# Vision tower on one core: feed-forward placed unit by unit, single-bank hand-offs, and an output stage on VectorE alone

## The chip, the cores and the metric

The kernel runs on one core of one Trainium2 chip. The metric is device time in microseconds (us) for one execution; lower is better. The engines are TensorE (PE in the profile; PEld is its weight load), VectorE (DVE), ScalarE (ACT), GpSimd (POOL) and SyncE (SP, which here only issues DMAs).

## The reference, cut to what matters

Sixteen images of 784 tokens and 64 channels pass a patch embedding, three graph layers, a four-layer state-space mixer, and at the end a feed-forward layer that is applied to the top-scored half of the tokens only:

```python
h = tok(x)                                    # embedding, 3 graph layers, output matrix
h = h + attn(_layernorm(h))                   # state-space layers, ends with  h @ Wout.T + bout
# feed-forward, on xn = _layernorm(h):
weights = (einsum('bsd,do->bso', xn, wr) + br)[..., 0]
_, idx = top_k(weights, s // 2)
sel_idx = idx[:, :s // 2 - 1]
sel = take_along_axis(xn, sel_idx)
y = gelu(sel @ w1 + b1) @ w2 + b2             # 64 -> 256 -> 64
y = y * weights[sel_idx]
h = h + (zeros.at[sel_idx].set(y) + xn)
```

The kernel computes `y` for every token and multiplies by a per-token weight `WM`, which is zero for tokens that were not selected.

## The kernel before, in words

One program, all fp32, with a hand-written instruction order on each engine and semaphores between them. The 16 images are eight pairs `g` (two images share the 128 partitions); pairs 0 to 3 are half `h`=0, pairs 4 to 7 half 1. Tokens are cut into `NT`=7 tiles of `TT`=112. `T` holds the normalized activations and later the feed-forward output, `RES` the residual; both are views of the tile `BIG`. `UC` is the channel-major copy. PSUM is `PS`, eight banks. A normalization is written `norm(q, h)`, the transposition of its result to `UC` is `transposes(q+1, h)`; `(5, 1)` therefore feeds the last projection of half 1 and `(6, h)` feeds the feed-forward of half h.

The change is in the last quarter, behind the last mixer step. There the engines do this:

- PE runs `transposes(6, 0)`, then the feed-forward of half 0, which `up` and `down` make. `up(g, q)` is two matmuls of 392 columns into two of the banks 0 to 3; ScalarE applies the GELU (`mlp_gelu`) into `HID`. `down(g, s)` is the second matrix for four tiles (s=0) or three (s=1) into bank 4 or 5, four matmuls a tile; ScalarE copies it to `T` (`y_out`, L1037), and GpSimd adds the bias b2 (`b2_added`, L1158). Each fp32 matmul of the code is two in the profile.
- Half 1 is meanwhile behind: VectorE finishes its mixer norm (L1387), PE makes all of `transposes(5, 1)` (L706, two banks in turn, copied out by ScalarE at L959), then `project(1, k)` (L801), VectorE adds the projection to `RES` (L1434), makes its statistics (L1343, L1350, L1335) and the last norm (L1358 to L1387). Between the projections PE has feed-forward parts of pairs 2 and 3 (`pair(2, k-1)`, `down(3, k-5)`).
- After `transposes(6, 1)` PE computes the router scores (L908). VectorE finds the threshold in 11 rounds: each counts over the scores (L1458), PE sums the counts with `radix(r)` (L831), VectorE updates the threshold (L1470 to L1457). Between two rounds PE has one part of a pair of half 1. Behind them come `masks` (L838, 21 matmuls of 16 columns), `ranks` (L845 to L850), and VectorE makes `WM` (L1489 to L1491).
- Output: VectorE multiplies pair g by `WM` (`weighted`, L1507). It adds `RES` itself for odd pairs (L1513); GpSimd adds it for even pairs (L1182), behind all eight `b2_added` in its queue. SyncE waits for pairs in order and issues two DMAs each (L506).

The piece of code that sets PE's order between the rounds:

```python
for g in range(HP, NP):
    for part in range(4):
        if r < len(RADIX):
            radix(r)
        elif r == len(RADIX):
            masks()
        elif r == len(RADIX) + 1:
            ranks()
        pair(g, part)
        r += 1
```

Of the kernel before, what the change touches and what calls it, by code (L numbers as in the profile page):

```python
# [46 lines left out]
YB0 = 4  # L47
# [5 lines left out]
STEPS = 2 * NL  # L53
ORDER = {(4, 1): (5, 0), (5, 0): (4, 1)}
# [3 lines left out]
PROJECT = [0, 0, 0, 0, 0, 0, 4, 7]  # L58
EVICT = [2, 2, 2, 4, 7, 7, 7, 7]
# [13 lines left out]
def tower(nc, x, w_embed, b_embed, w_gcn, b_gcn, w_tok, b_tok, edges, w_in, b_in, w_out, b_out,  # L73
# [3 lines left out]
    with ctx:  # L77
# [171 lines left out]
        y_w = sem("y_w")  # L249
        o_done = sem("o_done")  # L250
        o_late = sem("o_late")
# [155 lines left out]

        def by_dve(r, h):

            return 2 <= r and (r, h) <= (NL + 1, 0)  # L410
# [53 lines left out]
        def _(sp):  # L464
# [46 lines left out]
        def _(pe):  # L511
# [178 lines left out]
            def transposes(r, h, k0=0, k1=NT):  # L690
                for k in range(k0, k1):
# [5 lines left out]
                    b = 2  # L697
                    if r >= 5 and h == 1:
                        b = 6
                        pe.wait_ge(w_ev, NT * (r - 4))  # L700
                    if k >= 2:
# [3 lines left out]
                    for g in range(HP):  # L705
                        last = nc.tensor.transpose(PS[:, b + n % 2, TT * g:TT * g + TT],  # L706
# [84 lines left out]
            def project(h, k):  # L791
# [4 lines left out]
                if w >= 2:  # L796
                    pe.wait_ge(w_ev, w - 1)
                if h == 1:
                    all_evicted(pe, 5, h)
                for g in range(HP):  # L800
                    last = mm(PS[0:TT, 6 + w % 2, 128 * g:128 * g + 128], UC[:, HP * h + g, TT * k:TT * k + TT],  # L801
                              WL[:, 2, :], start=True, stop=True)
# [62 lines left out]
            def down(g, s):  # L865
                n = 2 * g + s
                pe.wait_ge(f_ev, 8 * g + 8)
                if n >= 2:
                    pe.wait_ge(y_ev, n - 1)
                for k in range(4 * s, min(4 * s + 4, NT)):  # L870
                    for a in range(2):
                        c0 = 128 * (k - 4 * s) + 64 * a
                        for r in range(2):
                            last = mm(PS[0:TT, YB0 + s, c0:c0 + 64], HID[:, g % 2, 2 * a + r, TT * k:TT * k + TT], W2[:, r, :],  # L874
                                      start=(r == 0), stop=(r == 1))
                last.then_inc(y_mm, 1)


            def pair(g, part):
                if part % 2:  # L880
                    down(g, part // 2)
                elif (g + 1) % HP:
                    up(g + 1, part)
                    up(g + 1, part + 1)
# [27 lines left out]
            r = 0  # L912
            for q in range(4):
                up(HP, q)
            for g in range(HP, NP):
                for part in range(4):
                    if r < len(RADIX):
                        radix(r)
                    elif r == len(RADIX):
                        masks()  # L920
                    elif r == len(RADIX) + 1:
                        ranks()
                    pair(g, part)
                    r += 1
# [3 lines left out]
        def _(act):  # L928
# [25 lines left out]
            def to_uc(r, h, k0=0, k1=NT):  # L954
                for k in range(k0, k1):
                    n = turned(r, h) + k
                    act.wait_ge(tp_mm, n + 1)
                    place, psum = time_order(r, h, k, PS[:, (6 if r >= 5 and h == 1 else 2) + n % 2, :])
# [623 lines left out]
```

## Time and profile before

| | us |
|---|---|
| median of 3 runs | 642.05 (639.87 to 650.37) |
| the profiled execution, its own time | 638.41 |
| its span, first to last instruction | 636.6 |
| PE busy / DVE busy / ACT busy / POOL busy | 519.3 / 438.0 / 266.8 / 162.4 |
| mean granted TensorE clock | 0.891 of full |

The busy times are for the whole program; the change touches only what runs after about 507 us of the span. In the clock's figures 1.00 is 2.4 GHz and 0.50 is 1.2 GHz; a value between them is a stretch with some of each. Durations of matmuls are modelled from their neighbours, so a contiguous run of them is read as a whole.

### The profile page before, as it was taken

The numbers are of one execution on the slowest core, as the hardware profiler recorded it, in microseconds if no ns is written. First come the engines' busy times: TensorE is split into PE (matmuls) and PEld (weight loads), VectorE is DVE, ScalarE is ACT, GpSimd is POOL, SyncE is SP. The second block draws the span as 40 slices with busy tenths as digits, with TensorE's granted clock in tenths as the row PEclk, the third lists the DMA queues.
The fourth block names the chain that finished last, engine by engine and source line by source line (L and its number), as shares of the span: only waits on it lengthen the run. The fifth ranks groups of instructions, "written<-read, shape, count | busy, mean of one in ns | idle before, by whom it ended". The sixth has DMA issues, their size and how long they took to land.

```text
span 636.6 us, 11938 instructions
## 1 busy us (share of the span) xinstructions
PE 519.3 (82%) x4534; PEld 440.4 (69%) x4534; DVE 438.0 (69%) x1435; ACT 266.8 (42%) x753; POOL 162.4 (26%) x140
## 2 busy tenths in 40 slices
PE   2698985999988299699998998998845989699950
PEld 2565555999988288577788787787734769377950
DVE  2346663655658968935888889879699937746391
ACT  3543330131220042248658658757724562344100
POOL 5011104000000500504335335335324300442143
PEclk9989897999997779689999999999996979779655
DMA  8874102300000000000020030000000000000009
GB/s 187 195 167 122 32 1 58 62 1 1 1 1 2 0 1 3 0 1 2 2 52 10 1 56 6 2 14 3 2 1 1 2 0 1 2 2 1 1 6 196
DMA packets 35107, 19.00 MB, mean 30 GB/s; under 512 B 33112, under 2 KB 33560, under 8 KB 35048
## 3 DMA queue, kind: packets, MB, share of 16 engines
q1 hardware_dynamic: 33928, 17.81, 12.9%
q8 instruction: 38, 0.62, 0.4%
q0 software_dynamic: 224, 0.19, 0.2%
q10 hardware_dynamic: 896, 0.20, 0.2%
q14 instruction: 21, 0.17, 0.1%
HBM read 11.32 MB, written 3.21 MB: 23 GB/s over the span
## 4 chain that ended last, share of the span: by engine, by line
PE 60%; DVE 17%; ACT 14%; issue 3%; DMA 2%; POOL 2%; SPq 1%; POOLq 0%; DVEq 0%; ACTq 0%
PE PS L874 8%; PE PS L657 8%; ACT XTB L1003 7%; PE PS L631 7%; PE PS L649 6%; PE PS L733 6%; PE PS L706 4%; ACT UC L959 4%; DVE POS L1343 3%; PE PS L552 3%; PE PS L564 3%; PE PS L862 3%; PE PS L744 3%; PE PS L541 2%; DVE UC L1246 2%
## 5 line engine op out<-in xcount | busy, mean ns | idle before, releaser
L1168 POOL TENSOR_TENSOR BIG<-BIG,XTB 112x512 f32<-112x512 f32 x56 | 71.7, 1281 | 128.1 <-ACT XTB L1003 128.1
L1343 DVE BATCH_NORM_STATS2 POS<-BIG 112x6 f32<-112x64 f32 x672 | 92.8, 210 | 15.6 <-POOL BIG L1168 14.7
L706 PE MATMUL PS<-IDENT,BIG 112*128 112x112 f32 x392 | 61.1, 301 | 44.9 <-DVE BIG L1387 29.6
L1003 ACT ACTIVATE XTB<-PS,ZT 112x64 f32<-112x64 f32 x448 | 96.5, 399 | 2.9 <-PE PS L657 2.5
L706 PEld LDWEIGHTS PS<-IDENT,BIG 112*128 112x128 f32 x392 | 46.7, 162 | 56.8 <-DVE BIG L1387 39.4
L959 ACT COPY UC<-PS 128x448 f32<-128x448 f32 x84 | 55.0, 729 | 63.1 <-PE PS L706 63.1
L657 PE MATMUL PS<-SWD,UC 128*112 128x128 f32 x448 | 68.2, 285 | 1.1 <-ACT XTB L1003 1.1
L948 ACT ACTIVATE UC<-XS,BIAS 128x784 f32<-128x784 f32 x24 | 22.6, 948 | 94.1 <-DVE XS L1308 94.1
L657 PEld LDWEIGHTS PS<-SWD,UC 128*112 128x112 f32 x448 | 53.4, 176 | 8.2 <-ACT XTB L1003 1.7
L874 PEld LDWEIGHTS PS<-R,XS 128*112 128x112 f32 x448 | 54.2, 207 | 2.2 <-issue 1.7
L874 PE MATMUL PS<-R,XS 128*112 128x64 f32 x448 | 55.7, 292 | 0.0
L1128 POOL TENSOR_TENSOR BIG<-BIG,BROW 112x512 f32<-112x512 f32 x14 | 17.2, 1262 | 143.6 <-DVE BIG L1335 143.6
L649 PE MATMUL PS<-BAND,BIG 112*128 112x168 f32 (+2 forms) x384 | 51.7, 297 | 0.0
L649 PEld LDWEIGHTS PS<-BAND,BIG 112*128 112x128 f32 x384 | 51.2, 195 | 0.0
L631 PE MATMUL PS<-WG,UC 128*112 128x128 f32 x336 | 43.8, 290 | 6.5 <-issue 6.5
L631 PEld LDWEIGHTS PS<-WG,UC 128*112 128x112 f32 x336 | 40.8, 186 | 9.8 <-issue 7.2
L733 PE MATMUL PS<-UC,XS 64*92 64x112 f32 x896 | 47.3, 259 | 0.0
L733 PEld LDWEIGHTS PS<-UC,XS 64*92 64x92 f32 x896 | 43.8, 157 | 2.4
L1318 DVE TENSOR_SCALAR BIG<-PS,DG 112x512 f32<-112x512 f32 x42 | 31.5, 750 | 17.2 <-PE PS L631 15.7
L1308 DVE TENSOR_TENSOR XS<-PS,DROW 128x784 f32<-128x784 f32 x24 | 23.3, 973 | 22.4 <-PE PS L649 22.4
L1028 ACT ACTIVATE XS<-PS,BIAS 128x392 f32<-128x392 f32 x64 | 32.2, 596 | 14.9 <-PE PS L862 14.9
L541 PE MATMUL PS<-IDENT,BIG 84*128 84x84 f32 x224 | 24.0, 270 | 15.0 <-ACT BIG L452 11.6
(187 smaller groups left out, 823.4 us busy)
## 6 DMA issues: line engine op xcount, KB each, us to landing
XS<-in_x SPq DMA_DIRECT2D x16, 588.0 KB
XS<-R SPq DMA_DIRECT2D x8, 448.0 KB, 8.0
out<-BIG SPq DMA_DIRECT2D x16, 196.0 KB, 3.7
POS<-in_pos SPq DMA_DIRECT2D x1, 392.0 KB, 13.8
R<-in_L_ffn_w SPq DMA_DIRECT2D x3, 64.0 KB, 2.2
CM<-in_L_attn_Dm ACTq DMA_DIRECT2D x4, 32.0 KB, 9.2
CM<-in_L_attn_Bm SPq DMA_DIRECT2D x4, 32.0 KB, 11.1
DIG<-in_digit SPq DMA_DIRECT2D x8, 0.7 KB, 4.4
```

The lines of the kernel that those rows point to most:

```text
L541: last = nc.tensor.transpose(PS[:, q, 84 * t:84 * t + 84], XP[:, e % 4, 5 * q + t, :], IDENT[0:84, 0:84])
L631: last = mm(PS[0:TT, n % 2, 128 * g:128 * g + 128], UC[:, HP * h + g, TT * k:TT * k + TT], WG[:, l, :], start=True, stop=True)
L649: last = mm(PS[:, 4 + 2 * (n % 2) + s, lo - HN * s:hi - HN * s], HW[:, k, g, :], w, start=not started, stop=True, skip_group_check=True)
L657: last = mm(PS[0:TT, b, 128 * g:128 * g + 128], UC[:, HP * h + g, TT * k:TT * k + TT], w, start=True, stop=True)
L706: last = nc.tensor.transpose(PS[:, b + n % 2, TT * g:TT * g + TT], T[:, k, 8 * h + 2 * g:8 * h + 2 * g + 2, :], IDENT[0:TT, 0:TT])
L733: last = mm(PS[0:TW, 4 + a, 0:TT].rearrange("p (g k c) -> p g k c", g=HP, c=4), TAPS[rows, l % 2, p, :], moving, start=(p == 0), stop=(p = ...
L874: last = mm(PS[0:TT, YB0 + s, c0:c0 + 64], HID[:, g % 2, 2 * a + r, TT * k:TT * k + TT], W2[:, r, :], start=(r == 0), stop=(r == 1))
L959: nc.scalar.copy(place, psum).then_inc(uc_ready, 1)
L1003: ins = nc.scalar.activation(GEL[:, n % 2, CH * b:CH * b + CH], PS[0:TT, DIRECT_BANK[u], CH * b:CH * b + CH], ACT.Gelu, bias=ZT[:, s % 2, ...
L1028: nc.scalar.activation(HID[:, g % 2, 2 * a + r, HN * s:HN * s + HN], PS[:, n % 4, 0:HN], ACT.Gelu_apprx_tanh, bias=BIAS[:, 4 + r:5 + r]).t ...
L1168: g_.tensor_tensor(tv, tv, GEL[:, u % 2, :].rearrange("p (b c) -> p b c", b=8), ALU.add).then_inc(gel_used, 1)
L1343: ins = v_.bn_stats(ST[:, h, 8 * k + b, :], src[:, k, 8 * h + b, :])
```

## The change

Five edits, in the host code's order on each engine:

1. The feed-forward is cut into *units*: `up(g, q)` as before, and `down(g, k)` for one tile instead of three or four. A pair is a list of `STEP`=11 units, four `up` of the next pair at the places `UP_AT` and seven `down` at `DOWN_AT`. Tables say how many units stand where: `BEFORE`=17 ahead of `transposes(5, 1)` (before the change all 22 of pairs 0 and 1), `WHILE` between the projections, `ROUND` between the threshold rounds.
2. `transposes(5, 1)` uses bank 6 alone and `project(1, k)` bank 7 alone; projection k may start when tile k is copied out (before: when all seven are), and tile k+1 is transposed ahead of it.
3. Between two threshold rounds stand 2 or 3 units (before: in turn two `up` and three or four tiles of `down`); behind round 0 stand two `up`.
4. `ranks` stands one unit behind `masks`; before, three `down` tiles lay between. More units now lie behind both.
5. VectorE adds `RES` for all pairs; GpSimd's L1182 and its semaphores go; SyncE waits for one semaphore.

```diff
+UP_AT, DOWN_AT = (0, 1, 6, 7), (2, 3, 4, 5, 8, 9, 10)
+STEP = 11
+BEFORE = STEP + 6
+WHILE = [18, 20, 21, 23, 25, 28, HP * STEP]
+ROUND = [0, 0, 2, 5, 7, 10, 12, 15, 17, 20, 22, 24, 25, HP * STEP]
...
-            for i in range(NP // 2):
-                for g, done in ((2 * i, o_done), (2 * i + 1, o_late)):
-                    sp.wait_ge(done, i + 1)
-                    for a in range(2):
-                        sp.dma_start(out_v[:, :, 2 * g + a, :], T[:, :, 2 * g + a, :]).then_inc(stored, 16)
+            for g in range(NP):
+                sp.wait_ge(o_done, g + 1)
+                for a in range(2):
+                    sp.dma_start(out_v[:, :, 2 * g + a, :], T[:, :, 2 * g + a, :]).then_inc(stored, 16)
...
+        def turn_bank(r, h, k):
+            if (r, h) == (5, 1):
+                return 6
+            return (6 if (r, h) == (6, 1) else 2) + (turned(r, h) + k) % 2
+        def project_bank(h, k):
+            return 7 if h == 1 else 6 + k % 2
...
-                if w >= 2:
+                if h == 1:
+                    pe.wait_ge(w_ev, w)
+                elif w >= 2:
                     pe.wait_ge(w_ev, w - 1)
-                if h == 1:
-                    all_evicted(pe, 5, h)
...
+            def ffn(h, i0, i1):
+                for j in range(i0, i1):
+                    g, i = HP * h + j // STEP, j % STEP
+                    if i in UP_AT:
+                        if (g + 1) % HP:
+                            up(g + 1, UP_AT.index(i))
+                    else:
+                        down(g, DOWN_AT.index(i))
...
-            for g in range(2):
-                for part in range(4):
-                    pair(g, part)
-            transposes(5, 1)
+            ffn(0, 0, BEFORE)
+            transposes(5, 1, 0, 1)
             for k in range(NT):
+                if k + 1 < NT:
+                    transposes(5, 1, k + 1, k + 2)
                 project(1, k)
-                if 1 <= k <= 4:
-                    pair(2, k - 1)
-                elif k > 4:
-                    down(3, k - 5)
+                ffn(0, WHILE[k - 1] if k else BEFORE, WHILE[k])
...
+            up(HP, 0)
+            up(HP, 1)
+            for r in range(len(RADIX)):
+                radix(r)
+                if r == 0:
+                    up(HP, 2)
+                    up(HP, 3)
+                ffn(1, ROUND[r], ROUND[r + 1])
+            masks()
+            ffn(1, ROUND[-3], ROUND[-2])
+            ranks()
+            ffn(1, ROUND[-2], ROUND[-1])
...
-            for g in range(0, NP, 2):
-                pool.wait_ge(y_w, g // 2 + 1)
-                t = T[:, :, 2 * g:2 * g + 2, :]
-                g_.tensor_tensor(t, t, RES[:, :, 2 * g:2 * g + 2, :], ALU.add).then_inc(o_done, 1)
...
-            for g in range(0, NP, 2):
-                weighted(g).then_inc(y_w, 1)
-                link(weighted(g + 1))
-                t = T[:, :, 2 * g + 2:2 * g + 4, :]
-                v_.tensor_tensor(t, t, RES[:, :, 2 * g + 2:2 * g + 4, :], ALU.add).then_inc(o_late, 1)
+            for g in range(NP):
+                link(weighted(g))
+                t = T[:, :, 2 * g:2 * g + 2, :]
+                v_.tensor_tensor(t, t, RES[:, :, 2 * g:2 * g + 2, :], ALU.add).then_inc(o_done, 1)
```

ScalarE's order follows PE's: `to_uc` and the GELUs and copies of each unit stand in the same sequence.

**PE around the first projections of half 1.** Names: the identity matmuls into 128x112 are a transposed tile, `WL,UC` a projection, `UC,R` an `up`, `R,XS` a `down` (four rows' worth a tile). Before:

```order
L706 MATMUL PS<-IDENT,BIG 128x112 [waits uc_ready,w_ev,t_ready]
L706 MATMUL PS<-IDENT,BIG 128x112 x3
L801 MATMUL PS<-WL,UC 112x128 [waits uc_ready,w_ev]
L801 MATMUL PS<-WL,UC 112x128 x3
L801 MATMUL PS<-WL,UC 112x128 [waits uc_ready,w_ev]
L801 MATMUL PS<-WL,UC 112x128 x3
L862 MATMUL PS<-UC,R 128x392 [waits f_ev] x4
L801 MATMUL PS<-WL,UC 112x128 [waits uc_ready,w_ev]
L801 MATMUL PS<-WL,UC 112x128 x3
L874 MATMUL PS<-R,XS 112x64 [waits y_ev,f_ev]
L874 MATMUL PS<-R,XS 112x64 x15
```

The first two rows are the last of seven transposed tiles, which all stand ahead of the first projection. With the change:

```order
L719 MATMUL PS<-IDENT,BIG 128x112 [waits w_ev,t_ready]
L719 MATMUL PS<-IDENT,BIG 128x112 x3
L719 MATMUL PS<-IDENT,BIG 128x112 [waits uc_ready,w_ev,t_ready]
L719 MATMUL PS<-IDENT,BIG 128x112 x3
L814 MATMUL PS<-WL,UC 112x128 [waits w_ev,uc_ready]
L814 MATMUL PS<-WL,UC 112x128 x3
L875 MATMUL PS<-UC,R 128x392 [waits f_ev] x2
L719 MATMUL PS<-IDENT,BIG 128x112 [waits uc_ready,w_ev,t_ready]
L719 MATMUL PS<-IDENT,BIG 128x112 x3
L814 MATMUL PS<-WL,UC 112x128 [waits w_ev,uc_ready]
L814 MATMUL PS<-WL,UC 112x128 x3
```

The projection moved up behind the second tile, and tiles, projections and units now alternate.

**PE from the masks on.** Names: `IDENT,CM` is `masks`, `GEB,TRI` and `GSB,TRI` are `ranks`. Before:

```order
L838 MATMUL PS<-IDENT,CM 112x16 x20
L874 MATMUL PS<-R,XS 112x64 [waits y_ev,f_ev]
L874 MATMUL PS<-R,XS 112x64 x11
L845 MATMUL PS<-GEB,TRI 112x112 [waits msk_rd]
...
L850 MATMUL PS<-GSB,TRI 112x112
L874 MATMUL PS<-R,XS 112x64 [waits y_ev,f_ev]
L874 MATMUL PS<-R,XS 112x64 x15
L874 MATMUL PS<-R,XS 112x64 [waits y_ev,f_ev]
L874 MATMUL PS<-R,XS 112x64 x11
```

With the change:

```order
L851 MATMUL PS<-IDENT,CM 112x16 x20
L888 MATMUL PS<-R,XS 112x64 [waits y_ev,f_ev]
L888 MATMUL PS<-R,XS 112x64 x3
L858 MATMUL PS<-GEB,TRI 112x112 [waits msk_rd]
...
L863 MATMUL PS<-GSB,TRI 112x112
L888 MATMUL PS<-R,XS 112x64 x12
L875 MATMUL PS<-UC,R 128x392 [waits f_ev] x4
L888 MATMUL PS<-R,XS 112x64 [waits y_ev]
L888 MATMUL PS<-R,XS 112x64 x11
L888 MATMUL PS<-R,XS 112x64 [waits y_ev,f_ev]
L888 MATMUL PS<-R,XS 112x64 x15
L888 MATMUL PS<-R,XS 112x64 [waits y_ev]
L888 MATMUL PS<-R,XS 112x64 x11
```

Before, ten `down` tiles lay behind the masks; now it is fourteen, and two `up` stand among them.

**GpSimd's last rows.** Before:

```order
L1158 TENSOR_TENSOR BIG<-BIG,BROW 112x7x128 [waits y_ev] x7
L1182 TENSOR_TENSOR BIG<-BIG 112x7x128 [waits y_w] x4
```

With the change only the bias additions are left:

```order
L1177 TENSOR_TENSOR BIG<-BIG,BROW 112x7x128 [waits y_ev] x7
```

The four additions of `RES` for the even pairs moved to VectorE.

## Rows read from the trace of the kernel before

**Rows 1.** Busy time by stretch (us; "PEclk" is the granted clock, then DMA share and rate).

```profile
541.10:551.80 10.70, 5.31 (x28) 4.11 (x28) 9.24 (x27) 4.18 (x8) 2.42 (x2) 0.68 0.01 2
613.10:636.60 23.50, 0.00 (x0) 0.00 (x0) 9.90 (x5) 0.44 (x1) 13.40 (x5) 0.50 0.66 137
```

**Rows 2.** Timeline, hand-off to half 1's projections: start, us, engine, [idle before <-releaser].

```profile
506.60 4.30 DVE L1387 TENSOR_TENSOR BIG<-BIG,NRM 112x512 f32<-112x512 f32 x7
507.55 1.59 PE L862 MATMUL PS<-UC,R 64*128 64x392 f32 x8
512.07 4.28 ACT L959 COPY UC<-PS 128x448 f32<-128x448 f32 x5
518.57 3.73 PE L801 MATMUL PS<-WL,UC 128*112 128x128 f32 x16 [1.09 <-ACT UC L959]
520.70 0.69 DVE L1434 TENSOR_TENSOR BIG<-PS,BIG 112x512 f32<-112x512 f32 x1 [9.79 <-PE PS L801]
```

**Rows 3.** Timeline, the projection stage of half 1.

```profile
524.71 3.27 PE L874 MATMUL PS<-R,XS 128*112 128x64 f32 x32
...
538.76 0.69 DVE L1434 TENSOR_TENSOR BIG<-PS,BIG 112x512 f32<-112x512 f32 x1 [1.51 <-PE PS L801]
```

**Rows 4.** The chain that ended last: two turns of the same stage in half 0.

```profile
466.47 0.61 DVE BIG L1434
...
468.89 0.61 DVE BIG L1434
```

**Rows 5.** Timeline, last transposition and router scores.

```profile
545.74 4.74 PE L706 MATMUL PS<-IDENT,BIG 112*128 112x112 f32 x24 [4.70 <-DVE BIG L1387]
...
551.84 2.84 PE L908 MATMUL PS<-UC,R 128*32 128x392 f32 x32 [0.62 <-ACT UC L959]
```

**Rows 6.** Timeline, threshold rounds 0 and 1, 4 and 5.

```profile
557.04 0.21 DVE L1459 TENSOR_SCALAR CNT<-CNT,SUMM 128x1 f32<-128x1 f32 x1
558.56 0.38 PE L831 MATMUL PS<-CNT,SUMM 128*128 128x1 f32 x2
...
561.84 0.38 PE L831 MATMUL PS<-CNT,SUMM 128*128 128x1 f32 x2 [1.29 <-DVE CNT L1459]
...
572.91 0.33 PE L831 MATMUL PS<-CNT,SUMM 128*128 128x1 f32 x2
...
575.21 0.38 PE L831 MATMUL PS<-CNT,SUMM 128*128 128x1 f32 x2 [0.45 <-DVE CNT L1459]
```

**Rows 7.** Timeline, round 10 and masks.

```profile
589.27 0.34 PE L831 MATMUL PS<-CNT,SUMM 128*128 128x1 f32 x2
...
591.45 5.80 PE L838 MATMUL PS<-IDENT,CM 128*112 128x16 f32 x42 [0.33 <-DVE CM L1477]
```

**Rows 8.** Busy time by stretch, rounds and what follows the masks (columns as in rows 1).

```profile
562.10:567.10 5.00, 5.00 (x35) 5.00 (x34) 1.73 (x6) 0.00 (x0) 2.04 (x1) 0.61 0.00 0
...
597.20:613.04 15.84, 15.83 (x89) 15.64 (x88) 11.43 (x16) 1.06 (x2) 2.08 (x1) 0.50 0.00 1
```

**Rows 9.** The chain that ended last, ranks and the feed-forward behind them.

```profile
601.82 0.09 PE PS L845
...
602.56 10.48 PE PS L874 x56
```

**Rows 10.** Timeline, the output stage.

```profile
604.96 2.09 DVE L1507 TENSOR_TENSOR BIG<-BIG,WM 112x896 f32<-112x896 f32 x2
...
608.10 2.09 DVE L1507 TENSOR_TENSOR BIG<-BIG,WM 112x896 f32<-112x896 f32 x2
...
613.62 2.75 POOL L1158 TENSOR_TENSOR BIG<-BIG,BROW 112x896 f32<-112x896 f32 x1 [9.14 <-ACT BIG L1037]
614.36 5.84 DVE L1507 TENSOR_TENSOR BIG<-BIG,WM 112x896 f32<-112x896 f32 x2
616.33 10.69 POOL L1182 TENSOR_TENSOR BIG<-BIG 112x896 f32<-112x896 f32 x4
```

**Rows 11.** The output DMAs by tile: duration min/median/max, first and last start.

```profile
L506 SPq DMA_DIRECT2D out<-BIG x16: 336/864/1163, 619.3 to 632.6; - x16
```

More of the change, by code:

```diff
@@ L248, in tower @@
         w_ev = sem("w_ev")
-        y_w = sem("y_w")
         o_done = sem("o_done")
-        o_late = sem("o_late")
         stored = sem("stored")
@@ L705, in transposes @@
                     for g in range(HP):
-                        last = nc.tensor.transpose(PS[:, b + n % 2, TT * g:TT * g + TT],
+                        last = nc.tensor.transpose(PS[:, turn_bank(r, h, k), TT * g:TT * g + TT],
                                                    T[:, k, 8 * h + 2 * g:8 * h + 2 * g + 2, :], IDENT[0:TT, 0:TT])
@@ L863, in up, with down @@
                        start=True, stop=True).then_inc(f_mm, 1)
-            def down(g, s):
+            def down(g, k):
+                s = k // 4
                 n = 2 * g + s
-                pe.wait_ge(f_ev, 8 * g + 8)
-                if n >= 2:
+                if k == 0:
+                    pe.wait_ge(f_ev, 8 * g + 8)
+                if k % 4 == 0 and n >= 2:
                     pe.wait_ge(y_ev, n - 1)
[L870 to L884, printed above, removed]
+                for a in range(2):
+                    c0 = 128 * (k - 4 * s) + 64 * a
+                    for r in range(2):
+                        last = mm(PS[0:TT, YB0 + s, c0:c0 + 64], HID[:, g % 2, 2 * a + r, TT * k:TT * k + TT], W2[:, r, :],
+                                  start=(r == 0), stop=(r == 1))
+                if k in (3, NT - 1):
+                    last.then_inc(y_mm, 1)
+            def ffn(h, i0, i1):
[6 more added lines that the diff above has]
+                        down(g, DOWN_AT.index(i))
             transposes(6, 0)
@@ L911, in _ @@
                             last.then_inc(r_mm, 1)
[L912 to L924, printed above, removed]
+            up(HP, 0)
[10 more added lines that the diff above has]
+            ffn(1, ROUND[-2], ROUND[-1])
         @block.scalar
@@ L957, in to_uc @@
                     act.wait_ge(tp_mm, n + 1)
-                    place, psum = time_order(r, h, k, PS[:, (6 if r >= 5 and h == 1 else 2) + n % 2, :])
+                    place, psum = time_order(r, h, k, PS[:, turn_bank(r, h, k), :])
                     nc.scalar.copy(place, psum).then_inc(uc_ready, 1)
@@ L1038, in y_out, with ffn @@
                                PS[0:TT, YB0 + s, 0:128 * nk].rearrange("p (k m) -> p k m", k=nk)).then_inc(y_ev, 1)
-            to_uc(6, 0)
-            mlp_gelu(0, 0)
-            mlp_gelu(0, 2)
-            for g in range(NP):
-                if g == HP:
-                    to_uc(6, 1)
-                    mlp_gelu(HP, 0)
-                    mlp_gelu(HP, 2)
-                for part in range(2):
-                    if (g + 1) % HP:
-                        mlp_gelu(g + 1, 2 * part)
-                    y_out(g, part)
-                if g == 1:
-                    to_uc(5, 1)
+            def ffn(h, i0, i1):
+                for j in range(i0, i1):
+                    g, i = HP * h + j // STEP, j % STEP
+                    if i in UP_AT and (g + 1) % HP:
+                        mlp_gelu(g + 1, UP_AT.index(i))
+                    elif i in (DOWN_AT[3], DOWN_AT[-1]):
+                        y_out(g, 0 if i == DOWN_AT[3] else 1)
+            to_uc(6, 0)
+            for q in range(4):
+                mlp_gelu(0, q)
+            ffn(0, 0, BEFORE)
+            to_uc(5, 1, 0, 1)
+            for k in range(NT):
+                if k + 1 < NT:
+                    to_uc(5, 1, k + 1, k + 2)
+                ffn(0, WHILE[k - 1] if k else BEFORE, WHILE[k])
+            to_uc(6, 1)
+            for q in range(4):
+                mlp_gelu(HP, q)
+            ffn(1, 0, HP * STEP)
         @block.gpsimd
```

26 lines of the change are left out of this document (13 added, 13 removed).

## The prediction

> **What bounds the kernel now.** I read the page first: PE is busy most of the span, so the program as a whole looks PE-bound. The last quarter, the only part touched, is not uniform, so I then split it into stretches and read each stretch's waits, its timeline and the granted clock. There are four stretches, and each has another limit.
>
> *Hand-off.* VectorE has normalized the first tile for half 1 at about 507.3 and all seven at 510.9, but adds the first projection only at 520.70, after 9.79 us of idling [rows 2]. Between them PE transposes all seven tiles, paced by ScalarE's copies (five in 4.28 us, 0.86 each), and projects only then, at the 1.2 GHz level (four projections' worth of 128-column matmuls: two projections in 3.73 us, 1.87 each).
>
> *Norm.* From VectorE's last projection add (538.76) to the first transposition of the last norm (545.74) are 7.0 us, in which PE stood still for 4.70 [rows 3, 5]. It comes back at half clock: PE was busy half of that stretch and the mean granted clock was 0.68 [rows 1].
>
> *Rounds.* Ten intervals from round 0 (558.56) to round 10 (589.27) took 30.7 us [rows 6, 7], 3.07 each. Where VectorE is what ends the wait, an interval is 2.30 (572.91 to 575.21).
>
> *Tail.* PE's last `down` ends at 613.04 [rows 9], the span at 636.6. Of these 23.5 us PE uses none [rows 1]. GpSimd makes the last bias addition (2.75) and only then the first of its four additions, 10.69 us in all; SyncE can't issue a store before 619.3 [rows 10, 11], and from there 16 transfers must go out one behind the other. So the end is: last matmul, one bias add, first GpSimd add, then the whole output's traffic.
>
> **Prices.** An `up` unit is 0.80 us at full clock (two in 1.59 [rows 2]), a `down` unit 0.82 (four in 3.27 [rows 3]), a projection 0.93 at full clock (half of the 1.87 that it took at half clock [rows 2]). At half clock seven `down` tiles take 10.48 [rows 9], 1.50 each. A transposed tile took 0.79 with its hand-offs at half clock (six in 4.74 [rows 5]); I take 0.5 inside a stream and 0.75 where copies pace it. A VectorE turn of the projection stage is 2.42 (466.47 to 468.89 [rows 4]). An output multiply or add on VectorE is 1.05 (three in 3.14, 604.96 to 608.10 [rows 10]), 2.1 a pair.
>
> **Step 1, units and single banks: the hand-off and the norm.** The program is the same up to 507.6, where PE has finished 17 units of pairs 0 and 1. Then comes: transposed tile 0, 0.57; its copy, 0.86 and 0.1 of hand-off, because bank 6 is alone and tile 1 can't start before (PE idles some 1.1); tile 1, 0.57; projection 0, 0.93. That is 507.6 + 0.6 + 1.1 + 0.6 + 1.0 = 510.9, when VectorE has just finished its multiplications. VectorE starts at 511.0 instead of 520.70. That is 9.7 us earlier, and the 9.79 us wait is gone.
>
> What is late next is PE. From projection 0 to projection 6 it has 11 units (8.9 us), five tiles (2.5) and six projections (5.7), 17.1 us with nothing left over, against 6 x 2.42 = 14.5 for VectorE. The added wait of a projection for the add before it holds up only what is queued on PE behind it; the add needs 0.7 and one to three units stand between, so I cost it at nothing. If those units were not there, it would be 0.9 a turn. Projection 6 ends at 528.0, VectorE adds at 528.1, and 7.0 us later, at 535.1, the last transposition could start. But 12 units (9.8) stand ahead of it on PE: it starts at 537.8. The 4.70 us idle goes and 2.7 us of the gain is handed back. Seven tiles at 0.75 and 0.5 for the last copy are 5.7 (6.1 before [rows 5]), so the router scores begin at 543.5 instead of 551.84: **8.3 us earlier**. Call that start S.
>
> **Step 2, rounds.** Round 0 can go when VectorE's first count is out, 557.04 + 0.21 = S + 5.4 (before S + 6.7, behind two more `up`) [rows 6]. Round 1 comes 3.3 later (561.84 - 558.56), S + 8.7; GELUs and more VectorE instructions fill it as before. The nine intervals from round 1 to 10 have 2, 3, 2, 3, 2, 3, 2, 3, 2 units. Two units and the sum matmul are 1.95 on PE, under VectorE's 2.30; three are 2.78, above it. Five at 2.3 and four at 2.8 are 22.7: round 10 at S + 31.4 (before S + 37.4). Masks start 2.2 later (589.27 to 591.45) and take 5.8 [rows 7], S + 39.4. But 24 units stand ahead of the masks instead of 30, so these are not saved, they are moved behind. I add a **2 us allowance** for the clock: before, PE fell to a mean of 0.61 right behind round 1, where it had idled [rows 6, 8], and the new order idles there as well.
>
> **Step 3, ranks and the feed-forward behind them.** One `down` at half clock, 1.5, covers VectorE's work on the masks; ranks take 0.74 (601.82 to 602.56 [rows 9]), S + 41.7. `WM` is ready 2.4 later (602.56 to 604.96 [rows 9, 10]), S + 44.1. Before, it was at S + 53.1; so VectorE's output work starts 9 us earlier in this count. PE then has 3 `down`, 2 `up`, 10 `down`. After the masks of before, the granted clock stayed at 0.50 for 15.84 us although PE was busy for 15.83 of them [rows 8]; only `down`, and ranks, ran there. Behind 567, where two `up` had followed four `down` at that level, the clock came back (rounds 4 and 5 of rows 6 already run at full). So I take half clock up to and through the two `up`, full behind: 3 x 1.5 + 3.2 + 10 x 0.82 = 15.9, PE ends at S + 57.6.
>
> The clock is where the Trainium skill would have it otherwise. "TensorE: Matmul & The Clock Gate", section "Part 1: The HAM clock gate", says that the throttled state is the default and that activity releases it. By that rule the steady stream behind the ranks would be at full clock soon and PE would end some 3 us earlier. The 15.83 busy us at 0.50 don't agree, so the rule is only a rival below.
>
> **Step 4, the output stage.** VectorE needs 7 x 2.1 = 14.7 for pairs 0 to 6: S + 58.8. It shares these microseconds with GpSimd's last bias additions: two multiplications took 5.84 beside GpSimd's additions instead of 2.09 [rows 10], 1.9 more each. One such meeting, 1.9: S + 60.7. Pair 7's bias addition ends 3.3 after PE (613.04 to 616.33 with the 2.75 us addition [rows 9, 10]): S + 60.9. The two bounds nearly meet. Pair 7 takes 2.1: S + 63.0. Its two stores: 0.9 for the first issue, then 4.0 from the last issue to the end of the span (632.6 to 636.6 [rows 11]): S + 67.9. The pairs before have left every 2.1 us; before, the 16 transfers went out in 13.3 us of issues, 1.7 a pair, so the queue keeps up. With the allowance: **S + 69.9**. Before it was S + 84.8. GpSimd's removed additions cost nothing more: nobody else waits for it.
>
> **Sum.** 543.5 + 69.9 = 613.4 for the span against 636.6, 23.2 less, of it 8.3 from the first two stretches and 14.9 from rounds and tail. The profiled execution took 638.41, 1.8 above its span, and the median of the runs 642.05, 3.6 above that. 613.4 + 1.8 + 3.6 = 618.8, so I say **619**. All times below are in the median's terms, 548.9 plus the time from S.
>
> **Rivals.**
> (a) *Half clock to the end.* If the two `up` don't bring the clock back, PE ends at 41.7 + 4.5 + 3.2 + 15.0 = S + 64.4; with 3.3, 2.1, 4.9 and the allowance S + 76.7: 626. For it: rows 8. Against it: the recovery behind round 1. Chance 0.17.
> (b) *VectorE as the bound of the tail.* If not one but four of the 16 operations are held up by 1.9, they are 24.4 instead of 16.8: 44.1 + 24.4 + 4.9 + 2 = S + 75.4, 624. Against it: GpSimd now has only two additions there. Chance 0.10.
> (c) *Clock back right after the masks.* PE then is done early and VectorE sets the end, 43.4 + 16.8 + 3.8 + 4.9 + 2 = S + 70.9, or 620: same as the forecast within its error. It is the mechanism of the page named in step 3, by which (a) couldn't be. Chance 0.06.
> (d) *Rounds at half clock.* The new rounds give VectorE the lead, so PE idles a little in each. If it stays at 1.2 GHz, two units are 3.6 with the sum matmul and three are 5.1; five and four of them make 38.4 instead of 22.7: 15.7 more, less the allowance, 633. Against it: in rounds 4 to 10 of before PE idled up to 0.45 a round and the rounds shown in rows 6 stayed short. Chance 0.11.
> (e) *Slower.* The single-bank hand-offs make PE wait in each turn of the projection stage, and the clock falls there too. That stage has no slack on PE: 23 units, seven tiles and seven projections are 28.7 us of work and would be 54. That is 25 more, 644; with (d) 660. It decides as soon as more than about 29 of the 67 units from 507.6 on run at half clock on the path beyond those I counted, 0.8 us each, against 23.2 gained. Against it: in the same stage before, PE with its wide `up` between held the full level for the stretch of 524.71. Chance 0.04, of it 0.03 beyond 2%.
> (f) *Better*: no clock loss in the rounds, shorter masks at full clock: 611 to 615. Chance 0.04.
> The forecast itself, 615 to 622, has 0.48.
>
> **How the numbers follow.** Cases (a), (b), (c) and the forecast lie between 615 and 628 and hold 0.81; the low edge takes in part of (f) and the high edge the near end of (d): 612 to 629. About 2% is what a measurement of this kernel can tell from no change; 2% under 642.05 is 629.2. Faster than that: forecast, (a), (b), (c), (f) and a little of (d), 0.88. Within 2%: the rest of (d) and a bit of (e), 0.09. Slower: 0.03.
>
> **What would show it.** VectorE's first projection add at about 511 and no idle over 1.5 us before the seven adds; PE without a gap up to the last transposition near 538; router scores near 543.5; rounds of 2.3 and 2.8 in turn; the first store within 3 us of `WM`, near 590, instead of 619; PE's end to the end of the span some 10 to 11 us instead of 23.5. The prediction is wrong if the granted clock in the projection stage or in the rounds lies well under 0.9, if a turn of the single banks takes over 3.2 us, or if VectorE's 16 last operations take over 20 us.

## The result and the profile after

The changed kernel takes 610.76 us in the median of 4 runs (606.64 to 615.38) against 642.97 (639.87 to 650.37); the ratio is 0.9516, 95% interval 0.9407 to 0.9625. It was measured three more times: 0.953 (0.9465 to 0.9595), 0.9593 (0.9528 to 0.9659) and 0.9548 (0.9485 to 0.9611). The forecast was 619 with a range of 612 to 629: the direction is right, the gain is larger, and the time lies 1.2 us under the range. The four medians of the changed kernel are 609.1 to 613.54, so the last of them would have been inside it. The profiled execution took 607.76, its span is 605.8. The traces of no_up_behind, both_new_again, after_fourth, bias_on_pe and all_new7 below are of executions over 1.5% above the fastest of their kernel, and what is read from one trace alone is called so.

The hand-off, in the timeline of the changed kernel; it answers to rows 2:

```profile
502.92 4.30 DVE L1401 TENSOR_TENSOR BIG<-BIG,NRM 112x512 f32<-112x512 f32 x7
503.67 0.60 PE L719 MATMUL PS<-IDENT,BIG 112*128 112x112 f32 x4
504.31 0.93 ACT L972 COPY UC<-PS 128x448 f32<-128x448 f32 x1
505.38 0.57 PE L719 MATMUL PS<-IDENT,BIG 112*128 112x112 f32 x4 [1.11 <-ACT UC L972]
505.79 1.04 PE L814 MATMUL PS<-WL,UC 128*112 128x128 f32 x8
507.15 0.68 DVE L1448 TENSOR_TENSOR BIG<-PS,BIG 112x512 f32<-112x512 f32 x1
...
523.51 0.69 DVE L1448 TENSOR_TENSOR BIG<-PS,BIG 112x512 f32<-112x512 f32 x1 [0.72 <-PE PS L814]
...
532.83 0.94 PE L719 MATMUL PS<-IDENT,BIG 112*128 112x112 f32 x8
...
537.87 2.84 PE L922 MATMUL PS<-UC,R 128*32 128x392 f32 x32 [0.62 <-ACT UC L972]
```

PE waits 1.11 us for the copy out of the single bank, as worked out, and VectorE adds the first projection as soon as its multiplications (502.92 + 4.30) are done. The 9.79 us of waiting are gone. The last add is 16.4 us behind the first, the last transposition starts with no gap on PE (the idle mark of rows 5, 4.70, has no counterpart), and the scores follow.

Threshold rounds, masks and the first output operation, same view; rows 6, 7 and 10 before:

```profile
543.34 0.38 PE L844 MATMUL PS<-CNT,SUMM 128*128 128x1 f32 x2 [1.11 <-DVE CNT L1473]
...
546.60 0.38 PE L844 MATMUL PS<-CNT,SUMM 128*128 128x1 f32 x2 [1.36 <-DVE CNT L1473]
...
548.95 0.38 PE L844 MATMUL PS<-CNT,SUMM 128*128 128x1 f32 x2 [0.45 <-DVE CNT L1473]
...
551.58 0.33 PE L844 MATMUL PS<-CNT,SUMM 128*128 128x1 f32 x2
...
569.02 0.38 PE L844 MATMUL PS<-CNT,SUMM 128*128 128x1 f32 x2 [0.34 <-DVE CNT L1473]
...
572.37 5.54 PE L851 MATMUL PS<-IDENT,CM 128*112 128x16 f32 x42 [1.45 <-DVE CM L1491]
...
581.21 1.09 DVE L1521 TENSOR_TENSOR BIG<-BIG,WM 112x896 f32<-112x896 f32 x1
...
583.45 19.46 SPq L518 DMA_DIRECT2D out<-BIG  x16
```

From round 1 on, rounds of 2.30 to 2.35 (546.60 to 548.95, bound by VectorE) and of 2.63 to 2.79 (to 551.58, bound by PE) alternate; 25.7 us from round 0 to round 10 instead of 30.7.

Between round 10 and the masks GpSimd got in the way:

```profile
569.28 2.08 POOL L1177 TENSOR_TENSOR BIG<-BIG,BROW 112x896 f32<-112x896 f32 x1 [8.76 <-ACT BIG L1049]
...
570.03 1.75 DVE L1490 TENSOR_SCALAR CM<-CM,KEY 128x784 f32<-128x784 f32 x1
```

The comparison with the threshold (L1490) took 1.75 while a bias addition of GpSimd ran. Before, the same operation took 0.63 with GpSimd idle:

```profile
590.23 0.63 DVE L1476 TENSOR_SCALAR CM<-CM,KEY 128x784 f32<-128x784 f32 x1
```

It also took 0.63 in old_rounds, where no addition ran beside it, and 1.75 in after_fourth, gpsimd_adds, old_handoff and both_new, where one did. PE waits for it, so the masks start 3.35 behind round 10 instead of 2.2.

The granted clock by stretch (columns as in rows 1), and the output stage:

```profile
503.60:532.80 29.20, 28.09 (x245) 24.18 (x245) 26.62 (x103) 15.34 (x24) 0.00 (x0) 1.00 0.00 1
...
543.30:549.00 5.70, 3.85 (x21) 2.03 (x21) 4.23 (x16) 3.48 (x8) 5.59 (x3) 1.00 0.01 1
549.00:572.30 23.30, 20.71 (x162) 16.14 (x162) 16.60 (x53) 11.30 (x22) 4.16 (x2) 1.00 0.00 1
...
577.80:584.60 6.80, 6.80 (x41) 6.74 (x41) 5.32 (x12) 0.00 (x0) 0.00 (x0) 0.50 0.03 7
584.60:587.60 3.00, 3.00 (x10) 1.21 (x9) 2.96 (x4) 1.65 (x3) 0.00 (x0) 0.50 0.92 188
587.60:591.00 3.40, 3.40 (x31) 3.40 (x29) 3.33 (x5) 1.30 (x3) 0.00 (x0) 0.82 0.93 192
591.00:596.30 5.30, 5.24 (x54) 5.09 (x52) 5.27 (x4) 0.86 (x3) 2.56 (x1) 1.00 0.71 145
```

```profile
591.32 2.56 POOL L1177 TENSOR_TENSOR BIG<-BIG,BROW 112x896 f32<-112x896 f32 x1 [19.96 <-ACT BIG L1049]
591.86 2.97 DVE L1521 TENSOR_TENSOR BIG<-BIG,WM 112x896 f32<-112x896 f32 x1
...
596.83 2.07 POOL L1177 TENSOR_TENSOR BIG<-BIG,BROW 112x896 f32<-112x896 f32 x1 [2.95 <-ACT BIG L1049]
596.99 2.85 DVE L1526 TENSOR_TENSOR BIG<-BIG 112x896 f32<-112x896 f32 x1
599.77 1.08 DVE L1521 TENSOR_TENSOR BIG<-BIG,WM 112x896 f32<-112x896 f32 x1
600.88 1.09 DVE L1526 TENSOR_TENSOR BIG<-BIG 112x896 f32<-112x896 f32 x1
```

The clock stays full through the rounds, falls within the masks, stays at half behind them and is back behind the two `up` (584.66 to 587.64). The stores start at 583.45 instead of 619.27. VectorE works from 581.21 to 601.97 without a pause, and two of its operations take 2.97 and 2.85 instead of 1.08: each began while a GpSimd bias addition ran and ended 1.0 us behind it, about as long as such an operation takes by itself. "SBUF — State Buffer", section "Who interferes with whom", of the Trainium skill says that a VectorE instruction with two SBUF inputs contends with a GpSimd instruction that reads SBUF, for a port pair that is locked for one of them, and that issue order decides which one waits. The trace agrees: 593.88 is GpSimd's end, 594.83 VectorE's. From PE's last matmul to the end of the span are 9.6 us instead of 23.5.

What the traces divide, from fixed events (us). "Stage" is the first of the units or tiles that the change moved, 507.55 before and 503.67 after:

| trace | stage to scores | scores to `WM` in use | scores to PE's end | scores to end |
|---|---|---|---|---|
| before, two traces | 44.3 | 53.1 | 61.2 | 84.8, 84.7 |
| changed, first three | 34.2 | 43.3 | 58.4 | 67.9, 68.0, 68.0 |
| changed, fourth | 34.3 | 45.1 | 60.0 | 69.7 |

Together 10.1 + 16.8 = 26.9 of the 30.8 us between the two spans. The other 3.9 lie before the stage, where the instructions are the same. In the fourth trace the clock fell 0.8 us into the masks, not 2.8, and they took 7.35 us instead of 5.54; that is its difference.

### The profile page after: what moved, and what is told of

It is laid out like the page before. It is cut to its first block, busy times and chain, and to the rows that moved or that the text cites. A ratio compares the mean times of both kernels' runs of the same rounds, so it can differ in the third digit from the quotient of the medians.

```text
span 605.8 us, 11943 instructions
## 1 busy us (share of the span) xinstructions
PE 505.4 (83%) x4534; PEld 427.4 (71%) x4534; DVE 440.0 (73%) x1439; ACT 267.0 (44%) x753; POOL 151.4 (25%) x136
## 4 chain that ended last, share of the span: by engine, by line
PE 57%; DVE 23%; ACT 13%; issue 3%; DMA 2%; SPq 1%; DVEq 0%; ACTq 0%
PE PS L669 8%; ACT XTB L1016 8%; PE PS L643 7%; PE PS L661 7%; PE PS L746 6%; PE PS L719 4%; PE PS L888 4%; ACT UC L972 4%; DVE POS L1357 4%; PE PS L564 3%; PE PS L576 3%; PE PS L757 3%; PE PS L553 2%; DVE UC L1260 2%; PE PS L875 2%
## 5 line engine op out<-in xcount | busy, mean ns | idle before, releaser
L719 PE MATMUL PS<-IDENT,BIG 112*128 112x112 f32 x392 | 58.4, 289 | 39.4 <-DVE BIG L1401 24.1
L719 PEld LDWEIGHTS PS<-IDENT,BIG 112*128 112x128 f32 x392 | 44.5, 156 | 51.4 <-DVE BIG L1401 35.3
L888 PEld LDWEIGHTS PS<-R,XS 128*112 128x112 f32 x448 | 49.1, 189 | 6.1 <-issue 5.0
L888 PE MATMUL PS<-R,XS 128*112 128x64 f32 x448 | 51.4, 274 | 0.0
## 6 DMA issues: line engine op xcount, KB each, us to landing
POS<-in_pos SPq DMA_DIRECT2D x1, 392.0 KB, 13.9
```

The costliest lines, as they stand in the source:

```text
L719: last = nc.tensor.transpose(PS[:, turn_bank(r, h, k), TT * g:TT * g + TT], T[:, k, 8 * h + 2 * g:8 * h + 2 * g + 2, :], IDENT[0:TT, 0:TT])
```

## The experiments

**The parts undone one at a time.** Base in the same sequence, the changed kernel unaltered:

> The changed kernel once more, unaltered, as the base for the three others. Its profile of before the stage of the change was 3.9 us ahead of the other kernel's (first transposed tile of half 1 at 503.67 instead of 507.55), although the instructions up to there are the same. If that is chance (clock phase), this run's first transposed tile lies anywhere between 503 and 510 and the stretch from it to the end stays at 102.1 us within 1. If it is a lasting effect of the change, the tile starts at 503 to 504 again. Time 607 to 615, ratio to before 0.94 to 0.96.

Measured 609.1 us, ratio to before 0.953 (0.9465 to 0.9595), span 606.7. The stage began at 504.5, and its length to the end was as before. So the lengths of these two traces agree to 0.1 us; why the stage began early stayed open until later traces.

`gpsimd_adds`, edit 5 undone:

```diff
+            for g in range(0, NP, 2):
+                pool.wait_ge(y_w, g // 2 + 1)
+                t = T[:, :, 2 * g:2 * g + 2, :]
+                g_.tensor_tensor(t, t, RES[:, :, 2 * g:2 * g + 2, :], ALU.add).then_inc(o_done, 1)
...
-            for g in range(NP):
-                link(weighted(g))
...
+            for g in range(0, NP, 2):
+                weighted(g).then_inc(y_w, 1)
+                link(weighted(g + 1))
```

> Changed kernel with edit 5 undone: GpSimd adds the residual for even pairs again. Theory A (the end is then last matmul, bias add, first GpSimd add, whole output traffic): from PE's end 3.3 + 2.9 + 17.4 us to the end instead of 9.5, so 14 us more than the changed kernel. Rival B (stores start earlier anyway because WM is early): GpSimd's adds only wait for WM, 4 us more or less.

Measured 630.64 us, ratio 0.9849 (0.9776 to 0.9922). From the scores to the end 81.8, and 80.5 in a second trace, instead of 68.0: 12.5 to 13.8 more, theory A. The first of the two includes masks of 7.3 us. The rival is out. The medians are 21.5 apart; the first trace also began its stage 5.9 late by chance (510.35 against 504.49), the second didn't (504.20). In the second trace GpSimd's four additions follow its last bias addition (chain that ended last):

```profile
591.28 0.49 ACT BIG L1052
591.77 0.07 issue
591.84 2.08 POOL BIG L1180
593.91 3.40 issue
597.32 2.10 POOLq L82
599.41 9.80 POOL BIG L1204 x4
```

and its first store starts at 601.5 instead of near 584.

`old_rounds`, edits 3 and 4 undone:

```diff
-ROUND = [0, 0, 2, 5, 7, 10, 12, 15, 17, 20, 22, 24, 25, HP * STEP]
+ROUND = [0, 2, 6, 8, 11, 13, 17, 19, 22, 24, 28, 30, 33, HP * STEP]
...
+            up(HP, 2)
+            up(HP, 3)
             for r in range(len(RADIX)):
                 radix(r)
-                if r == 0:
-                    up(HP, 2)
-                    up(HP, 3)
```

> Changed kernel with edits 3 and 4 undone by the table: all four up units before round 0, the parts of before between the rounds, three down tiles between masks and ranks. Theory A: WM at 53.1 us from the scores instead of 43.3, VectorE then needs 16.8 and up to 3.8 for meetings with GpSimd, so 9 to 10 us more than the changed kernel. Rival B: the tail is bound by PE's last down tile, and PE ends at 61.2 instead of 58.4, so 3 us more.

Measured 625.63 us, ratio 0.9793 (0.9726 to 0.986). By the trace, `WM` is in use 50.3 us behind the scores instead of 43.3 and the end comes at 73.2 instead of 68.0. That is 5.2, between the two: the end was bound by VectorE as in A, but it met GpSimd once, not twice, and that trace lost no clock behind round 1 and little in the masks (the scores to round 10 took 35.5, not 37.4). PE's end, 58.4, is the same as in the changed kernel, so rival B's bound wasn't the one that decides. The medians are 16.5 apart (625.63 against 609.1). The traced execution is the fastest of five, with the highest granted clock, and began its stage 7.0 us late (511.49 against 504.49); with the 5.2 that explains 12.2. What the four others lost beyond that isn't traced.

`old_handoff`, edits 1 and 2 undone:

```diff
-BEFORE = STEP + 6
-WHILE = [18, 20, 21, 23, 25, 28, HP * STEP]
+BEFORE = 2 * STEP
+WHILE = [22, 24, 28, 30, 33, 39, HP * STEP]
...
-            transposes(5, 1, 0, 1)
+            transposes(5, 1)
```

> Changed kernel with edits 1 and 2 undone for half 1's projections: 22 units ahead of the seven transposed tiles, two banks in turn, projections only behind all seven, feed-forward parts of before between them. Theory A: VectorE waits 9.8 us for the first projection again, PE idles 4.7 before the last transposition, and the scores start 9 to 10 us later: 9 to 10 us more. Rival B (the rounds or the tail absorb a part): under 5 us more.

Measured 633.96 us, ratio 0.9892 (0.9806 to 0.9978), but with runs from 622.38 to 645.08. The trace has the old wait back (timeline):

```profile
514.95 3.30 PE L809 MATMUL PS<-WL,UC 128*112 128x128 f32 x14 [1.09 <-ACT UC L965]
517.07 0.69 DVE L1439 TENSOR_TENSOR BIG<-PS,BIG 112x512 f32<-112x512 f32 x1 [9.12 <-PE PS L809]
```

and scores at 549.6 instead of 538.7 with an equal start: 10.9, and 13.9 to the end (620.6 against 606.7), since the rounds also took 1.1 more and the masks 7.4 instead of 5.5. Theory A. The medians are 25 apart and the traces 14: the traced execution is the fastest of five, with a mean granted clock of 0.912, and the others had 0.875 to 0.898. Where they lost it isn't traced; it stays open.

**Edit 5 alone**, on the kernel before:

> The kernel before with edit 5 alone: VectorE adds the residual for all pairs. Theory A (a VectorE-bound tail): WM comes 53.1 us behind the scores, 16.8 us of VectorE work, 3.8 us of meetings with GpSimd, 3.8 to the end: 77.5 from the scores instead of 84.8, 7 us less than before. Rival B (bound by the last down tile, as undoing edit 5 cost 13.8 in the profile): 61.2 + 3.3 + 2.1 + 4.9 = 71.5, 13 us less.

Measured 631.26 us, ratio 0.9876 (0.9806 to 0.9947); scores to end 75.9, so 8.9 less than before, nearer to A. VectorE worked from 604.97 to 623.83 without a pause, again with one operation of 2.84. So edit 5 is worth 9 on the old order and 12.5 to 13.8 on the new one. The new order without edit 5 gave only 2.9 to 4.2 behind the scores (81.8 and 80.5 against 84.7): an early `WM` needs a fast output stage.

**Where the clock comes back behind the masks.** Both kernels take all four `up` of a pair first; the first also puts two more units ahead of the masks (the second pair of lines):

```diff
-UP_AT, DOWN_AT = (0, 1, 6, 7), (2, 3, 4, 5, 8, 9, 10)
+UP_AT, DOWN_AT = (0, 1, 2, 3), (4, 5, 6, 7, 8, 9, 10)
...
-ROUND = [0, 0, 2, 5, 7, 10, 12, 15, 17, 20, 22, 24, 25, HP * STEP]
+ROUND = [0, 0, 2, 5, 7, 10, 12, 15, 17, 20, 22, 26, 27, HP * STEP]
```

> Changed kernel with the units in another order: all four up units of a pair first, and two more units ahead of the masks, so that no up stands behind the masks. Theory A (in this tail the clock only comes back behind wide matmuls): granted clock 0.50 from the middle of the masks to PE's end, thirteen down tiles at 1.5 us, PE ends 62 us behind the scores instead of 58.4, the span 3 us more. Rival B (a busy PE gets the clock back whatever it runs): PE ends near 54, and VectorE sets the end, no change.

Measured 620.55 us, ratio 0.9606 (0.9496 to 0.9717). Thirteen `down` in one stream took 19.63 us, 1.51 each, all at half clock; PE ended 66.0 behind the scores, the span 74.9 (68.0 in the changed kernel). A's mechanism, larger than forecast, since the rounds before took 3 us more, the last of them at half clock. Four of its five executions took 619.83 to 622.18 and one 610.76, so the traced one is the usual one, not the only one.

> Changed kernel with the same table of rounds but all four up units of a pair first, so that one up stands ahead of ranks and one behind, and fourteen down tiles follow. Theory A: the clock is back within some 3 us of the second up, PE ends at 55 to 57 us from the scores, VectorE sets the end, no change within 1 us. Rival B: one up at a time isn't enough, fourteen down tiles at half clock, PE ends at 64 to 65 and the time is 6 us more.

Measured 620.89 us, ratio 0.9663 (0.9588 to 0.9738). My theory A is wrong here: 21.19 busy us at 0.50 behind the second `up`, and PE's end at 68.4. That is above B's 64 to 65 too, since here as well the clock fell in the last rounds and round 10 came at 34.3 instead of 31.1.

```profile
586.90:589.50 2.60, 2.60 (x13) 1.37 (x13) 1.16 (x5) 0.75 (x2) 0.00 (x0) 0.50 0.00 0
589.50:591.10 1.60, 1.60 (x5) 0.51 (x4) 1.37 (x4) 0.32 (x1) 0.00 (x0) 0.50 0.00 0
591.10:612.30 21.20, 21.19 (x114) 20.98 (x112) 14.28 (x14) 2.71 (x5) 2.91 (x1) 0.50 0.65 134
```

Two `up` side by side brought it back in all four traces of the changed kernel; one on each side of ranks did not in this one. Over all 17 traces: of eleven with two `up` side by side behind the masks the clock came back behind them in nine; of six without (two of before, only_vector_adds, old_rounds and the two here) it came back in none up to PE's end. The six differ from the eleven in other ways too, so this is a strong sign and not a proof.

**Is the early start chance?** Second and third traces:

> The kernel before, unaltered, for a second trace of it. In the eight traces of seven other programs and in the first trace of this one, the last embedding add lies between 94.9 and 101.3 us though the code up to there is the same. If that is chance from execution to execution, this trace differs from the first one (97.5) by some microseconds either way. If it belongs to the program, it is 97.5 within 0.8 again.

Measured 637.74 us, ratio to itself 0.9994 (0.9949 to 1.004). Last embedding add at 100.5 instead of 97.5: by chance. From there on the two traces of before agree to 0.2 us up to the scores, and to 0.1 from there to the end.

> The changed kernel with GpSimd adding for the even pairs again, a second trace. By chance: last embedding add anywhere from 95 to 101. If it belongs to the program: 100.6 within 0.8 as in its first trace.

Measured once, 620.81 us; last embedding add at 95.1, in its first trace 100.6. The stretch from 60 to 80 us shows where the 6 us went, first trace, then second:

```profile
60.00:80.00 20.00, 19.65 (x123) 12.34 (x124) 9.91 (x21) 3.47 (x5) 0.00 (x0) 0.66 0.25 61
```

```profile
60.00:80.00 20.00, 19.12 (x168) 12.47 (x172) 14.56 (x31) 6.58 (x11) 1.81 (x2) 1.00 0.26 66
```

One program, PE busy in both, 0.66 or 1.00 granted, 123 or 168 matmuls done.

> The changed kernel a third time, as the base for the next one and for a third trace. By chance: last embedding add anywhere from 95 to 101. If it belongs to the program: 94.9 to 95.6 as in its two traces. From the scores to the end 68 within 1 in both cases.

Measured 610.94 us, ratio 0.9593 (0.9528 to 0.9659); last embedding add 93.6, and 101.0 in the fourth trace. So the changed kernel, too, draws late starts.

**A better version?** Three `down` of pair 3 behind the scores, and the score rows transposed without waiting for the threshold:

```diff
+            ffn(0, HP * STEP - LEFT, HP * STEP - LEFT + 1)
             for r in range(len(RADIX)):
                 radix(r)
...
-                pe.wait_ge(msk_rd, 1)
                 for v, row in enumerate((WROW, GTR, EQR)):
+                    if v == 1:
+                        pe.wait_ge(msk_rd, 1)
```

> Two additions to the changed kernel: the last three down tiles of pair 3 stand behind the scores, one ahead of round 0 and two ahead of round 1, where PE idled 1.11 and 1.36 us; and the seven transpositions of the score rows among the masks don't wait for the threshold any more. Theory A: the scores start 2.4 us earlier, the rounds take as long as before within 0.5 us, and masks end 1.4 us earlier: 3.8 us less than the changed kernel. Rival B: the tiles delay round 1 by what they gained, and only the 1.4 us of the masks are left.

Measured 609.17 us, ratio 0.9452 (0.9373 to 0.9531). In its trace, stage to scores 32.0 (2.2 less), scores to round 10 unchanged within 0.3, `WM` in use at 40.9 (2.4 less), end at 65.5. In sequence with the changed kernel:

> The changed kernel with the three down tiles moved behind the scores and the early transpositions of the score rows, a second time, now in one sequence with the changed kernel. In its first trace it was 4.7 us shorter from the first transposed tile of half 1 to the end (97.5 instead of 102.1 to 102.2), but started that stage 6 us later. If the late start was chance, it is 4 to 5 us faster than the changed kernel here. If it belongs to the program, it is 1 us slower.

Measured 609.22 us, ratio 0.9525 (0.9466 to 0.9585), the changed kernel 0.9593 (0.9528 to 0.9659). From the stage on each stretch up to `WM` was shorter again, but in that trace the clock didn't come back behind the two `up`: ten `down` took 15.19 us instead of 8.66, and the end came at 72.4. The changed kernel, then this one:

```profile
587.58 8.66 PE L888 MATMUL PS<-R,XS 128*112 128x64 f32 x80
```

```profile
590.64 15.19 PE L890 MATMUL PS<-R,XS 128*112 128x64 f32 x80
```

The stage also began late, at 510.33, although the last embedding add was early (94.9). The stretch from 300 to 320 us shows a second place of chance, the changed kernel first:

```profile
300.00:320.00 20.00, 18.57 (x203) 16.62 (x204) 17.83 (x81) 14.88 (x65) 7.08 (x6) 1.00 0.01 2
```

```profile
300.00:320.00 20.00, 19.31 (x111) 16.80 (x112) 12.39 (x46) 9.69 (x41) 5.09 (x4) 0.66 0.00 1
```

It cost 5 us here, and in the traces of old_rounds and all_new7 as well. No difference is shown between the two kernels.

**Which bound ends the tail.** b2 put into the bank by PE, for pairs 6 and 7:

```diff
+                if g >= LATE and k % 4 == 0:
+                    mm(PS[0:TT, YB0 + s, 0:128 * nk].rearrange("p (k m) -> p k m", k=nk), ONES[0:1, 0:TT], row,
+                       start=True, stop=True)
```

> The changed kernel a fourth time, as the base for the next two. Scores to the end 68 us if the clock comes back behind the two up units, 74 to 75 if it stays at half as in one of the two traces of the version with the moved tiles.

Measured 613.54 us, ratio 0.9548 (0.9485 to 0.9611); clock back behind the two `up`, scores to end 69.7.

> Changed kernel in which PE puts b2 into the bank for pairs 6 and 7, one matmul of 512 or 384 columns ahead of each half, and GpSimd's two additions for them go. Theory A (the end of the changed kernel is VectorE's 16 operations with two meetings with GpSimd of 1.9 us, and PE's end close behind): VectorE's operations take 16.8 to 17 us instead of 20.8, PE ends 2 to 2.5 us later from the scores and now sets the end; 67.4 from the scores instead of 68.0, no difference that can be measured. Rival B (VectorE is slow in the tail for another reason, such as the stores): its 16 operations still take over 20 us.

Measured 624.72 us (611.24 to 625.96). The first fourteen of VectorE's 16 operations ran from 589.32 to 604.74, 1.1 each with a pause of 0.35, stores in flight: without GpSimd none is slow, so rival B falls. But the clock didn't come back, a bias matmul pair cost 1.6 to 2.0, where the 2 to 2.5 us for four of them meant 0.5 to 0.6, and VectorE waited 12.14 for PE. Five of the six executions took 624.44 to 625.96, so the traced one is typical. The end, 81.1, says nothing of A's 67.4.

> The version with three down tiles behind the scores and early transpositions of the score rows, and with b2 by PE for pair 7 alone. Theory A: VectorE meets GpSimd once, 40.9 + 16.8 + 1.9 + 3.8 = 63.4 us from the scores, and PE's end gives 63.1; with 2.2 us from the earlier scores 6.8 us less than the changed kernel from the first transposed tile to the end. Rival B: one of the two meetings wasn't on the path, 65.5 as without it.

Measured 611.73 us, ratio 0.9574 (0.9518 to 0.9631). One meeting (2.97), as expected. The clock came back behind the two `up` and was lost again in the `down` behind the first 512-column bias matmul, which took 1.11 at full clock; PE's end at 64.6, and 71.3 to the end. Rival B's question is not answered; the bias on PE is no gain.

## Why the prediction was off, step by step

The mechanism was right; sizes were off. The span came 7.6 us under the forecast. Of these, 3.9 lie in a term put at nothing: the sum took the 507 us ahead of the change as they stood in one trace, and gave them no spread. Another 2.0 are step 2's allowance for the clock, which wasn't needed, and 1.7 are step 1's terms for PE. In step 4 one miss was hidden by others. The 3.9 are luck: without them, 610.76 + 3.9 is 614.7, inside the range.

- **Step 1, hand-off and norm: right, 1.7 us too small a gain.** Forecast against measured, from the first transposed tile: first projection add 3.4 / 3.5; last 20.5 / 19.8; last transposition 30.2 / 29.2; scores 35.9 / 34.2. The mis-sized terms are the seven paced tiles (5.7 forecast, 5.0 measured), the stream of 11 units, tiles and projections (17.1, measured 16.4) and the 12 units behind it (9.7 from the last add to the transposition, measured 9.3). PE is what is late next, as said. One turn of the single banks, the last, took 3.24 (520.27 to 523.51), over the 3.2 that I had named as a bad sign; it has three `down` in it.
- **Step 2, rounds: right but for the allowance of 2 us.** Round 0 at S + 5.4 / 5.5, round 10 at 31.4 / 31.1. The 2 us for the clock was not spent: 1.00 in 543.3 to 572.3, although PE idled 1.11 and 1.36 there. That before lost its clock behind the same idling [rows 6, 8] was not a reason enough. The loss is real in other orders: in no_up_behind and up_at_ranks round 10 came 3.2 to 3.3 later, 2.6 of it in the last two rounds, at half clock. The masks began at 34.5, not 33.6, although round 10 was early: the comparison that GpSimd held up cost 1.1, a meeting that I hadn't looked for.
- **Step 3, clock behind the masks: right in this kernel**, half through the two `up` and full behind, PE's end at S + 58.4 against 57.6. It is not safe: with the two `up` 2.5 us apart it failed in the one trace (up_at_ranks), and with them side by side it failed in both_new_again and bias_on_pe. That spacing matters is the likelier reading of up_at_ranks, whose median is also about 10 us above the changed kernel's, but 3.2 of these come from its rounds, and one trace doesn't show it. Rival (a) is therefore real, as a chance of an execution. Rival (c), by which a busy PE gets its clock back, fell twice more: 21.19 and 19.63 busy us without the clock.
- **Step 4, output stage: right in kind, the count of meetings wrong.** `WM` at 43.3 against 44.1, since one operation that a GpSimd addition had held up before (1.71 us) took 0.28. Two meetings with GpSimd, not one: VectorE's 16 operations took 20.8 us, not 18.7. That is over the 20 us that I had named as a sign of being wrong, and it was. It doesn't show in the sum, since `WM` was early and since the end came 3.8 behind VectorE's last operation where I took 4.9 (a store was issued in 0.34 us in the median, before in 0.86). With the unspent allowance these make 67.9 against 69.9.
- **The start: a term that I didn't have.** 3.9 us of the span were gained before the stage. I took the profiled execution of before as typical there; its own repeats differ by 3 us in the last embedding add, and all programs, with the same instructions there, by 7.7 (93.6 to 101.3). With the second place, at 300 us, the stage begins anywhere from 502.45 to 513.89 in the eleven traces whose instructions are the same up to it. My range had bounds for every step of the change and none for the 500 us that it leaves alone. 3.9 + 1.7 + 2.0 are the 7.6 between the forecast span and 605.8. How much of the medians' gain is such luck isn't settled: the four series differ by 25.8 to 33.5, the traced stages by 26.9.
- Rivals (b), (d) and (e) did not occur in the changed kernel: two slow operations, not four; full clock in the rounds and in the projection stage. Rival (f), no loss in the rounds and shorter masks, 611 to 615, is nearest to what happened: the rounds ran at full clock and the masks took 5.54, not 5.8. I gave it a chance of 0.04, and the allowance had no better reason than one trace of another order.

## What to carry to other kernels

Follow what each part of a stage waits for, and undo the parts one at a time: behind the scores, the early input alone gave 3 to 4 us, the fast consumer alone 9, and both together 17. A last stream of TensorE can run at half or at full clock with the same instructions, and what stands side by side in it seems to bear on which; trace such a stage more than once before you price it. Give the range a term for the part of the program that isn't changed: here it moved by 6 us between executions of one program, and by 11 between traces of programs with the same instructions in it.

## What the runs showed that I had not expected

- The same instructions took 6 us more or less within the first 100 us, with a granted clock of 0.66 or 1.00 in 60 to 80 us, and 5 us more or less between 300 and 320 us.
- A PE stream busy to 99.9% kept 1.2 GHz for 21.2 us (up_at_ranks). Two neighbouring `up` behind the masks ended that state in nine of eleven traces; two that ranks separate did not in their one trace, nor did two `up` and four one-row matmuls of 512 and 384 columns in that of bias_on_pe.
- A VectorE comparison on the way to the masks took 1.75 us instead of 0.63 in every trace that I looked at in which a GpSimd addition ran beside it.
- At half clock a one-row fp32 matmul of 512 columns cost 2.04 us and at full clock 1.11, as its two recorded passes stood in the stream.
